# Attention over graph windows: the four streams' sums return by plain loads, an add and plain stores, and one target stream is gathered

### What is the reference?

```python
Q = (x @ WQ).reshape(N, H, dh)
K = (x @ WK).reshape(N, H, dh)
V = (x @ WV).reshape(N, H, dh)
Eh = (edge_attr @ WE).reshape(-1, H, dh)
score = K[src] * Q[dst] * (1.0 / np.sqrt(dh)) * Eh
s = jnp.exp(jnp.clip(jnp.sum(score, axis=-1), -5.0, 5.0))
msg = V[src] * s[:, :, None]
wV = jax.ops.segment_sum(msg, dst, num_segments=N)
Z = jax.ops.segment_sum(s, dst, num_segments=N)
h_attn = (wV / (Z[:, :, None] + ATTN_EPS)).reshape(N, D)
```

### What was edited?

In the attention, all four streams of a group are now returned and none is accumulated. SyncE loads the old sums of the group's four windows into a new buffer (`bands`), VectorE adds the window sums to it in one instruction, and ScalarE loads the four base numbers into registers and issues four plain stores from that buffer. ScalarE does this in its step for the group of two steps before, between the copy of the turned edges and the exponential. Stream 3, of the widest window (3 chunks), is no longer picked from a window: its target rows are gathered by GpSimd with a fifth indirect DMA and transposed. SyncE's order of loads changes to offsets, bands, windows, edges. The bases are clamped at 0 in the setup, and the loads of bases into registers, in all stages, no longer carry a check of bounds at run time.

```diff
@@ -95,7 +95,7 @@
 PASS_PLAN = Plan(picked=(0, 1), returned_parts=(0, 1, 2))
-ATTEND_PLAN = Plan(picked=(0, 1, 2, 3), returned_parts=())
+ATTEND_PLAN = Plan(picked=(0, 1, 2), returned_parts=(0, 1, 2))
 def part_of(b, j):
@@ -458,8 +458,8 @@
             dve.tensor_copy(edge_rows_f[0:G, :, :], edge_rows[0:G, :, :]).then_inc(ends_converted, 1)
             dve.wait_ge(ends_converted, 1)
-            dve.tensor_scalar(base_rows[0:G, :], edge_rows_f[0:G, 1, 0:GROUP:P], float(g.N - WINDOW), None,
-                              ALU.min).then_inc(bases_ready, 1)
+            dve.tensor_scalar(base_rows[0:G, :], edge_rows_f[0:G, 1, 0:GROUP:P], float(g.N - WINDOW), 0.0,
+                              ALU.min, ALU.max).then_inc(bases_ready, 1)
             dve.wait_ge(bases_ready, 1)
             dve.tensor_copy(base_rows_i[0:G, :], base_rows[0:G, :]).then_inc(bases_ready, 1)
             dve.tensor_tensor(offsets[0:G, :].rearrange("p (j q) -> p j q", q=P),
@@ -826,7 +826,8 @@
     first, n = streams[0], len(streams)
     assert tuple(streams) == tuple(range(first, first + n))
     _, bases = g.nc.values_load_multi_w_load_instructions(
-        g.bases[0:1, bass.ds((i + b * g.PAIRS) * TILES + first, n)], [eng.engine], min_val=0, max_val=g.N - WINDOW)
+        g.bases[0:1, bass.ds((i + b * g.PAIRS) * TILES + first, n)], [eng.engine], min_val=0, max_val=g.N - WINDOW,
+        skip_runtime_bounds_check_because="setup clamps every base to 0 .. N - WINDOW")
     return dict(zip(streams, bases))
@@ -869,15 +870,14 @@
         wait_for_scatters(s, pool, b, n_pairs + runs)
-def load_bands(g, s, sp, runs, i, b, table, bands, plan):
+def load_bands(g, s, sp, runs, i, b, table, band_of, plan):
     bases = load_bases(g, sp, i, b, plan.returned)
     for j in plan.returned:
         sp.wait_ge(s["scattered"][b][j], 16 * (i + runs))
         gate(g, sp)
-        sp.dma_start(bands[b][:, chunks_in_sums(b, j), :].rearrange("p c f -> p (c f)"), window_of(table, bases[j], b, j)
-                     ).then_inc(s["bands_loaded"][b], 16)
+        sp.dma_start(band_of(b, j), window_of(table, bases[j], b, j)).then_inc(s["bands_loaded"][b], 16)
 def return_bands(g, s, act, runs, i, b, bases, window, plan):
...
@@ -1564,8 +1567,9 @@
         messages = [sb(f"messages{b}", [P, TILES, AT]) for b in range(2)]
         unused = sb("unused", [P, 1])
         near_offsets = [sb(f"near_offsets{b}", [P, GROUP], I16) for b in range(2)]
-        windows = [sb(f"windows{b}", [P, CHUNKS, D]) for b in range(2)]
-        target_row = [sb(f"target_row{b}", [P, CHUNKS, P]) for b in range(2)]
+        windows = [sb(f"windows{b}", [P, max(plan.pick_chunks, TILES), D]) for b in range(2)]
+        target_row = [sb(f"target_row{b}", [P, max(plan.pick_chunks, TILES), P]) for b in range(2)]
+        fetched = [sb(f"fetched{b}", [P, len(plan.fetched), D]) if plan.fetched else None for b in range(2)]
         spread = [sb(f"spread{b}", [P, CHUNKS, P]) for b in range(2)]
         window_sums = [sb(f"window_sums{b}", [P, CHUNKS, AT]) for b in range(2)]
         gathered = [[sb(f"gathered{b}0", [P, TILES, D]), windows[b][:, 0:TILES, :]] for b in range(2)]
@@ -1574,13 +1578,36 @@
         result = [window_sums[b][:, 0:TILES, :] for b in range(2)]
         rounds = ((3,), (0, 1), (2,))
-        round_at = (0, 3, 6)
+        first_returned = min(r for r, streams in enumerate(rounds) if streams[0] in plan.returned)
+
+        def chunks_in_round(b, r):
+            return sum(SPANS[b][j] for j in rounds[r])
+
+        def round_at(b, r):
+            return sum(chunks_in_round(b, q) for q in range(r))
         def place_of(b, j):
             r = [j in streams for streams in rounds].index(True)
             at = sum(SPANS[b][k] for k in rounds[r] if k < j)
             return r, at
+
+        def sums_at(b, j):
+            r, at = place_of(b, j)
+            return round_at(b, r) + at
+
+        bands = [sb(f"bands{b}", [P, CHUNKS - round_at(b, first_returned), AT]) for b in range(2)]
+
+        def band_of(b, j):
+            at = sums_at(b, j) - round_at(b, first_returned)
+            return bands[b][:, at:at + SPANS[b][j], :].rearrange("p c f -> p (c f)")
+
+        def window_result_of(b, j):
+            at = sums_at(b, j)
+            if j in plan.returned:
+                return g.attn_sums, band_of(b, j)
+            return g.attn_sums, window_sums[b][:, at:at + SPANS[b][j], :].rearrange("p c f -> p (c f)")
+
         ps_turn = ps("ps_turn")
         ps_target = ps("ps_target")
         ps_edge = ps("ps_edge")
@@ -1595,21 +1622,21 @@
                 at = e * TILES + j
                 return gathered[b][e][:, j, :], g.x1_table[:, :], numbers[b][:, at:at + 1]
+            def ends_of(b, j):
+                source, target = end(b, j, 0), end(b, j, 1)
+                if j not in plan.fetched:
+                    return [source]
+                return [source, (fetched[b][:, plan.fetched.index(j), :], *target[1:])]
+
             def result_of(b, j):
                 return g.attn_sums[:, :], targets_to[b][:, j:j + 1], result[b][:, j, :]
-
-            def window_result_of(b, j):
-                r, at = place_of(b, j)
-                at += round_at[r]
-                return g.attn_sums, window_sums[b][:, at:at + SPANS[b][j], :].rearrange("p c f -> p (c f)")
             in_its_form(
                 g, pool,
                 lambda eng: gather_and_scatter(g, s, eng, 0, lambda b, j: [end(b, j, 0), end(b, j, 1)],
                                                result_of, PAIRS),
                 lambda eng: gather_and_add_windows(
-                    g, s, eng, 0, lambda b, j: [end(b, j, e) for e in range(1 + (j in plan.fetched))],
-                    window_result_of, PAIRS, plan))
+                    g, s, eng, 0, ends_of, window_result_of, PAIRS, plan))
         @block.sync
         def _(sp):
@@ -1631,24 +1658,39 @@
                                  g.edge_attr_128[bass.ds(first + 3 * g.QUARTER, count), :]
                                  ).then_inc(s["edges_loaded"][b], 16)
-            def load(i, b, windowed, remain=2):
-                if windowed:
+            def general(sp):
+                def step(i, b, remain=2):
+                    load_edges(i, b, remain)
+                    load_offsets(g, s, sp, 0, i, b, g.offset_table, offsets, "same_ready")
+
+                for i in loop(sp, 0, PAIRS - 2):
+                    step(i, 0)
+                    step(i, 1)
+                for remain in (1, 0):
+                    step(PAIRS - 1 - remain, 0, remain)
+                    step(PAIRS - 1 - remain, 1, remain)
+
+            def windowed(sp):
+                def step(i, b, remain=2, with_bands=True):
+                    load_offsets(g, s, sp, 0, i, b, g.near_table, near_offsets, "target_rows_found")
+                    if with_bands:
+                        load_bands(g, s, sp, 0, *ahead(i, b, -4), g.attn_sums, band_of, plan)
                     load_windows(g, s, sp, 0, i, b, g.x1_table, windows, plan)
-                load_edges(i, b, remain)
-                if windowed:
-                    load_offsets(g, s, sp, 0, i, b, g.near_table, near_offsets, "target_rows_found")
-                else:
-                    load_offsets(g, s, sp, 0, i, b, g.offset_table, offsets, "same_ready")
-
-            def over_pairs(windowed):
-                for i in loop(sp, 0, PAIRS - 2):
-                    load(i, 0, windowed)
-                    load(i, 1, windowed)
+                    load_edges(i, b, remain)
+
+                for i in range(2):
+                    step(i, 0, with_bands=False)
+                    step(i, 1, with_bands=False)
+                for i in loop(sp, 2, PAIRS - 2):
+                    step(i, 0)
+                    step(i, 1)
                 for remain in (1, 0):
-                    load(PAIRS - 1 - remain, 0, windowed, remain)
-                    load(PAIRS - 1 - remain, 1, windowed, remain)
-
-            in_its_form(g, sp, lambda _: over_pairs(False), lambda _: over_pairs(True))
+                    step(PAIRS - 1 - remain, 0, remain)
+                    step(PAIRS - 1 - remain, 1, remain)
+                for b in range(4):
+                    load_bands(g, s, sp, 0, *ahead(PAIRS, b, -4), g.attn_sums, band_of, plan)
+
+            in_its_form(g, sp, general, windowed)
         @block.tensor
         def _(pe):
@@ -1686,7 +1728,7 @@
             def turn_fetched(i, b):
                 for j in plan.fetched:
-                    mm = pe.transpose(ps_target[:, j * P:(j + 1) * P], gathered[b][1][:, j, :], g.ident[:, :])
+                    mm = pe.transpose(ps_target[:, j * P:(j + 1) * P], fetched[b][:, plan.fetched.index(j), :], g.ident[:, :])
                 if plan.fetched:
                     mm.then_inc(s["target_rows_picked"][b], 1)
@@ -1803,13 +1845,22 @@
             def copy_window_sums(i, b):
-                wait_for_scatters(s, act, b, i)
+                wait_for_scatters(s, act, b, i, plan.accumulated)
```

(53 more changed lines are left out.)

### Where does the old version spend its time?

The page is one execution under the profiler, slowest core; times in us unless marked ns, Lnnn a source line. Parts: engine busy times, 40 slices in busy tenths (PEclk is TensorE's granted clock), DMA queues, the critical chain, the costliest instruction groups (busy, mean ns, idle before and its releaser), DMA issues. The chain is left out here.

```text
span 4892.7 us, 113795 instructions
## 1 busy us (share of the span) xinstructions
PE 4195.9 (86%) x26286; PEld 3300.4 (67%) x26286; DVE 3017.2 (62%) x8045; ACT 1461.3 (30%) x3054; POOL 2651.1 (54%) x2995
## 2 busy tenths in 40 slices
PE   7799999987999999879999994049999997589953
PEld 6677777776777777767777773048888886544433
DVE  4366666643666666436666666866666666856588
ACT  2211111122111111221111114754444443333367
POOL 1376777713777767127777662148888885000034
PEclk9999999999999999999999997579999999989955
DMA  7788787877777777786777776879999997720358
GB/s 261 242 242 240 240 241 240 241 264 254 208 206 207 206 206 207 237 272 203 206 206 206 206 206 194 287 213 189 188 183 188 182 188 157 245 95 0 116 207 290
DMA packets 826420, 1023.57 MB, mean 209 GB/s; under 512 B 117191, under 2 KB 696838, under 8 KB 826342
## 3 DMA queue, kind: packets, MB, share of 16 engines
q1 hardware_dynamic: 474470, 512.91, 34.5%
q0 software_dynamic: 165040, 336.74, 27.5%
q10 hardware_dynamic: 186832, 173.00, 10.5%
HBM read 654.02 MB, written 368.18 MB: 209 GB/s over the span
## 5 line engine op out<-in xcount | busy, mean ns | idle before, releaser
L768 POOL DMA_INDIRECT gathered_m<-sums,numbers_m x1176 | 1117.2, 950 | 466.5 <-issue 366.5
L1203 ACT ACTIVATE hidden_m<-ps_hidden_m,bm_col 128x512 f32<-128x512 f32 x294 | 202.0, 687 | 1793.8 <-PE ps_hidden_m L1087 1793.8
L768 POOL DMA_INDIRECT gathered_m<-in_x_dram,numbers_m x588 | 559.0, 951 | 239.7 <-issue 189.1
L1097 PE MATMUL ps_msg_m<-Wm2n_sb,hidden_m 128*128 128x128 f32 x4704 | 573.4, 275 | 0.2 <-issue 0.2
L1083 PE MATMUL ps_hidden_m<-turned_m,Wm_sb 128*128 128x512 f32 x1176 | 556.9, 596 | 0.0
L1087 PE MATMUL ps_hidden_m<-turned_m,Wm_sb 128*128 128x512 f32 x1176 | 552.6, 592 | 0.0
L1097 PEld LDWEIGHTS ps_msg_m<-Wm2n_sb,hidden_m 128*128 128x128 f32 x4704 | 548.9, 192 | 0.4 <-issue 0.4
L1159 PE MATMUL ps_sum_m<-messages_m,spread_m 128*128 128x128 f32 x4410 | 540.8, 275 | 2.4 <-DVE messages_m L1287 2.4
L1297 DVE TENSOR_TENSOR window_sums_m<-ps_sum_m,bands_m 128x256 f32<-128x256 f32 (+1 forms) x882 | 405.8, 488 | 192.0 <-PE ps_sum_m L1159 174.7
L1159 PEld LDWEIGHTS ps_sum_m<-messages_m,spread_m 128*128 128x128 f32 x4410 | 515.8, 192 | 4.4 <-DVE messages_m L1287 2.9
L768 POOL DMA_INDIRECT gathered_t<-x_table,numbers_t x392 | 390.0, 995 | 129.7 <-issue 113.9
(11 more groups left out here) (189 smaller groups left out, 7425.8 us busy)
## 6 DMA issues: line engine op xcount, KB each, us to landing
bands_m<-sums SPq DMA_DIRECT2D x441, 128.0 KB
bands_m<-sums SPq DMA_DIRECT2D x294, 192.0 KB
sums<-window_sums_m ACTq DMA_DIRECT2D x294, 192.0 KB
sums<-window_sums_m ACTq DMA_DIRECT2D x441, 128.0 KB, 2.4
sums_in_u<-sums SPq DMA_DIRECT2D x98, 512.0 KB
sums<-new_sums_u POOLq DMA_DIRECT2D x98, 512.0 KB, 4.6
near_offsets_m<-near_table SPq DMA_DIRECT2D x294, 128.0 KB
bands_m<-sums SPq DMA_DIRECT2D x441, 64.0 KB
```

The costliest lines, as they stand in the source:

```text
L768: pool.indirect_dma_start(out=into, out_offset=None, in_=table, in_offset=bass.IndirectOffsetOnAxis(ap=index, axis=0)).then_inc(s["gathere ...
L1097: mm = pe.matmul(ps_msg[:, j * D:(j + 1) * D], hidden[m][:, j * P:(j + 1) * P], g.Wm2n_sb[:, m, :], start=(m == 0), stop=(m == 1))
L1203: act.activation(hidden[0][:, :], ps_hidden[0][:, :], ACT.Relu, bias=g.bm1_col[:, 0:1]).then_inc(s["hidden_ready"][0], 1)
```

### How fast was the old version?

| | |
|---|---|
| time, median of 3 runs | 4893.36 us (4891.3 to 4899.8) |
| the profiled execution's own time | 4894.78 us |
| its span | 4892.7 us |
| PE / DVE / ACT / POOL busy, whole span | 86% / 62% / 30% / 54% |
| the same from 3400 to 3500 us (attention) | 93% / 69% / 43% / 86% |
| granted clock there | 1.00 |
| DMA share and rate there | 0.93, 185 GB/s |

### What was expected?

The prediction took GpSimd to bound the attention before and ScalarE's loop after: 7.1 + 1.9 + 0.8 = 9.8 us against 9.0 us, 79 us more over 98 groups. It forecast 4972 us, range 4890 to 5040 us.

### Did it help?

The edit hardly moved the run time (-0.37%).

The changed kernel takes 4873.8 us (median of 5 runs, 4870.0 to 4884.73) against 4893.36 us for the kernel before (median of 5 runs, 4888.41 to 4899.8): a ratio of 0.9963, 95% interval 0.9950 to 0.9976. It is 0.4% faster, where 4972 us, 1.6% slower, was forecast.

What follows compares the result with a forecast made beforehand.

Steps and rivals of the forecast that it cites:

- the price of ScalarE's loop: Attention after the change: time for each group of ScalarE's loop with stores and loads of bases, put at 9.8 us.
- GpSimd bound the kernel before: Attention before the change: four gathers and four accumulating DMAs fill GpSimd's 9.0 us for each group.
- The message passes stay as they are: Message passes: bounded by TensorE, so the change leaves their time as it was.
- After the change ScalarE's loop is the limit, not TensorE or GpSimd: Attention after the change: ScalarE's order sets the pace at 9.8 us, with GpSimd at about 6.5 and TensorE at 7.7.
- The four stores take 1.9 us in the loop: Attention, ScalarE ahead of the next exponential: four stores add 1.9 us, estimated from 2.14 us in the message pass.
- The loads of the four bases take 0.8 us ahead of the stores: Attention, ScalarE's loop: loading four bases without checks of bounds adds 0.8 us, estimated from 1.28 us in the message pass.
- The loop without the stores takes 7.1 us: Attention: sources, first window sums, TensorE's projections and copy of the edges need about 7.1 us, from 8.06 less about 1.1.
- The sum: Attention: loop, stores and loads, 7.1 + 1.9 + 0.8 = 9.8 us for each group, against 9.0 us before.
- the margin of 0.8 us: Attention: 9.8 us forecast against 9.0 us before, 0.8 us for each of 98 groups, 79 us more.
- The strongest way to the other side: Attention: stores and loads hardly hold ScalarE up; 7.8 to 7.9 us each group, kernel 4785 us; faster had chance 0.20.

### Why was the prediction wrong in direction, though it named the right engine?

The main cause of the measured outcome: the change took the attention off GpSimd's 8.95 us for each group and put it on a loop of ScalarE with TensorE, which takes 8.74 us. In this loop ScalarE runs the exponential, copies the turned sources and the first window sums, TensorE then sums and projects and turns the next edges, ScalarE copies these, issues the four stores in 1.89 us, and only then runs the next exponential. The gain is the small difference, 0.21 us for each group. With the same four stores split over ScalarE's two waits for TensorE, and nothing else altered, the pace fell to 7.93 us and the kernel to 0.9812 of the one before. The place of the stores in ScalarE's order alone therefore takes away 1.5 percentage points of the 1.9 that the change brings with the stores split.

The forecast was 9.8 us for each group and 4972 us, slower by 1.6%. Its failed step is the price of ScalarE's loop, and in it above all the loads of the bases, which were added as 0.8 us and cost the loop 0.07 us.

Point by point:

- **GpSimd bound the kernel before.** Right. With three accumulating DMAs for each group instead of four and the same bytes, the kernel before ran at 8.22 us for each group, 0.9845 of its time, while the DMA engines' rate rose from 186 to 204 GB/s. GpSimd had no free time in either. The run also lowered the number of packets, by about 7% for each group, so that it does not exclude by itself a limit of the DMA engines by packets; an accumulate took GpSimd 0.95 us in both kernels, which speaks against one.
- **The message passes stay as they are.** Right: TensorE is busy throughout from 1400 to 1800 us in both kernels.
- **After the change ScalarE's loop is the limit, not TensorE or GpSimd.** Right. VectorE's add cut to a seventh or an eighth left the pace at 8.72 us, the picks of stream 3 put back on TensorE left it at 8.78 us, and the stores in ScalarE's waits brought 7.93 us. GpSimd, forecast at 6.5 us, waits 2.3 us of the 8.74, and TensorE, forecast at 7.7 us, is busy 87% of them, 7.6 us.
- **The four stores take 1.9 us in the loop.** Right: 1.89 us in the step shown, 1.98 us in the next.
- **The loads of the four bases take 0.8 us ahead of the stores.** This is the step that failed most. Measured: the first store starts 0.07 us after the end of the copy before it. The forecast took 1.28 us from the message pass of the kernel before, between the end of a 0.19 us copy and the first store, and trimmed it for the checks. Two things were wrong with that. The checks of bounds were a larger part than the 0.5 us taken off: with them back, the gap in the attention was 0.96 us, so they cost 0.9 us, and the kernel was 2.4% slower than before. And what is left of the loads runs beside the copy of the edges, which takes 0.58 us: the first store comes 0.65 us after the start of that copy, so the loads' time must not be added to it. The Trainium skill says in "Advanced Engine Details and Errata", section "Sequencer Loop", that the sequencer reads an instruction and, if it is one for its engine, pushes it into a queue for engine instructions. The trace agrees: in the kernel with the split stores, a store is issued at 3604.75 us while the copy of the keys runs from 3603.87 to 3604.88 us.
- **The loop without the stores takes 7.1 us.** Too long by about 0.5 us. In the changed kernel it is 8.64 us less 1.89 us of stores, 0.07 us ahead of them and 0.13 us behind them, 6.55 us. The forecast took the 8.06 us of an old stretch and subtracted the one wait that it saw, 1.1 us. That makes 6.96 us, and 7.1 us is 0.14 us more. A further 0.3 us lie in this: with nothing to wait for, ScalarE's short instructions overlap. From the start of the exponential to the first copy of window sums pass 0.70 us (2.11 us before, with the wait), though the exponential and the two copies behind it add up to 0.23 + 0.57 + 0.20 = 1.00 us. From that copy to the copy of the edges it is 5.27 us instead of 5.37 us, the last 0.1 us.
- **The sum.** 7.1 + 1.9 + 0.8 = 9.8 us was forecast and 8.74 us measured as the mean (6.55 + 1.89 + 0.07 + 0.13 = 8.64 us in the step shown). The two errors, 0.73 and 0.55 us, point the same way and are together larger than the margin of 0.8 us on which the sign hung. The range ended at 4890 us, 3 us below the time before, though a chance of 0.20 was given to faster. With the checks left in, the forecast of "slower" would have come true, and at more than the 9.8 us: 10.18 us for each group. The loads with their checks account for 0.9 us of the 1.44 us more, and TensorE, then busy 80%, also ran part of the time at its lower clock (0.93 granted).
- **The strongest way to the other side** was that stores and loads hardly hold ScalarE up, with 7.8 to 7.9 us for each group, just above TensorE's 7.7 us, and 4785 us. It is not how the change came out faster: the stores do hold ScalarE up, by 1.89 us, and the loop is shorter than 8.95 us all the same. The kernel with the split stores comes near that place: 7.93 us, and 0.9812 of 4893.36 us is 4801 us.

The Trainium skill says in "DMA: Bandwidth & Descriptors", section "Issuing engines are not separate DMA queues", that spreading DMAs over engines saves only the time of issuing them, "which is usually small relative to the DMA itself". For one store the trace agrees: 1.89 / 4 = 0.47 us of the queue, against a median of 2.7 us until one of the smallest has landed. But four of them in a row hold ScalarE for 1.89 us in a closed loop, and there this time counts in full, whereas ScalarE does not wait for the landing in it.

What stays open: with the checks of bounds back each group takes 1.44 us more; 0.9 us of it can be seen in ScalarE's queue, and which part of the rest is the lower clock's and which that of the checks in SyncE's loads was not separated. That gathering stream 3 instead of picking it gives room for the band buffers is read from the sizes of the buffers; its effect on time was tried only with two blocks of rows fewer kept in SBUF.

### What carries over to other kernels?

The time in which an engine issues DMAs is invisible in its busy share (ScalarE was busy 41% by the profile and in the loop that set the pace); when DMAs move to an engine, find the closed loop in which they stand and look for waits in that engine's own order that can hold them, each of at most the wait's length: the stores moved as one block of 1.9 us gained nothing, and 0.8 us of them in each of two waits gained 1.5%. Do not add the time of register loads to that of the copy ahead of them without looking whether they overlap, and do not take a gap from another stage without asking from which moment it counts and what else ended it. If a sign hangs on a margin of 0.8 us in 9, let the range reach well to the other side.

### What was not expected of the hardware?

- Checks of bounds on register values cost more than the loads themselves: 0.9 us for four bases on ScalarE. Without checks the first store came 0.65 us after the start of the copy ahead of the loads, 0.07 us after its end.
- DMA engines with a busy share of 0.92 were not the limit: with three accumulating DMAs for each group instead of four, and the same bytes, they carried 204 GB/s instead of 186, at a share of 0.96.
- A slower pace came with a lower clock: with the checks TensorE's busy share fell from 87% to 80%, and the granted clock from 1.00 to 0.93. Eight matmuls of 1.89 to 1.99 us took 3.23 us in a step of that stretch.
